# A fused conditional feed-forward with 16-bit quantisation: order of the piece maxima, of the product maximum, and the first output codes

**Trace summary.** One profiled execution on the slowest core, in us unless ns is written; L12 is line 12 of the kernel. 1 busy time (PEld: TensorE's weight loads), 2 busy tenths in 40 slices (PEclk: granted clock), 3 DMA queues, 4 the chain that ended last, 5 costly groups with the idle time before them and its releaser, 6 DMA issues.

```text
span 1000.9 us, 13508 instructions
## 1 busy us (share of the span) xinstructions
PE 901.5 (90%) x4904; PEld 487.6 (49%) x4904; DVE 647.9 (65%) x739; ACT 451.1 (45%) x474; POOL 4.0 (0%) x17
## 2 busy tenths in 40 slices
PE   6999998999999999999999999970019999999998
PEld 5999993444444444444444444430004444444443
DVE  0355778746556555367787879679967788766511
ACT  1112341343334333488888884218865444444100
POOL 0000000000000000000000000000000000000000
PEclk9999999999999999999999999995559999999999
DMA  8998864323352222589999635999987799978221
GB/s 281 375 379 299 296 213 158 126 95 126 126 224 108 100 104 94 221 304 373 381 356 350 246 130 200 393 422 381 418 345 259 281 342 349 346 280 327 84 84 63
DMA packets 68054, 251.23 MB, mean 251 GB/s; under 512 B 6002, under 2 KB 6002, under 8 KB 68018
## 3 DMA queue, kind: packets, MB, share of 16 engines
q1 hardware_dynamic: 58642, 200.30, 55.0%
q10 hardware_dynamic: 9376, 50.48, 12.3%
HBM read 177.09 MB, written 73.66 MB: 251 GB/s over the span
## 4 chain that ended last, share of the span: by engine, by line
PE 76%; DMA 9%; DVE 7%; ACT 3%; issue 3%; DVEq 0%; POOL 0%; SPq 0%; ACTq 0%; POOLq 0%
PE bank L679 13%; PE bank L678 13%; PE bank L677 13%; PE bank L627 11%; PE bank L718 6%; PE bank L719 6%; PE bank L720 6%; DMA back_ring<-product_scratch 4%; DMA up_ring<-up_scratch 4%; DVE act_codes L1030 2%; PE wt_bank L638 1%; ACT umag L580 1%; PE bank L615 1%; DMA x_ring<-in_x_dram 1%; PE bias_bank L719 1%
## 5 line engine op out<-in xcount | busy, mean ns | idle before, releaser
L501 ACT ACTIVATE stage<-bank 128x512 f32<-128x512 f32 x192 | 110.0, 593 | 208.7 <-PE bank L679 157.4
L718 PE MATMUL bank<-wt_down,o_even 128*128 128x512 f16 x192 | 73.9, 385 | 76.9 <-DVE o_even L1100 76.9
L677 PE MATMUL bank<-xq_head,wt_gate 128*128 (+1 forms) x336 | 127.9, 381 | 4.3 <-DVE xq_head L878 4.3
L679 PE MATMUL bank<-xq_head,wt_gate 128*128 (+1 forms) x336 | 128.1, 381 | 0.0
L678 PE MATMUL bank<-xq_head,wt_gate 128*128 (+1 forms) x336 | 128.0, 381 | 0.0
L677 PE MATMUL bank<-xq_head,wt_up 128*128 x336 | 127.3, 379 | 0.0
L678 PE MATMUL bank<-xq_head,wt_up 128*128 x336 | 127.3, 379 | 0.0
L679 PE MATMUL bank<-xq_head,wt_up 128*128 x336 | 127.3, 379 | 0.0
L891 DVE TENSOR_REDUCE tile_max<-stage 128x1 f32<-128x1536 f32 (+1 forms) x62 | 108.4, 1748 | 25.4 <-ACT stage L501 25.4
L627 PE MATMUL bank<-xt,w_ring 128*128 128x128 f32 x1024 | 121.7, 278 | 2.2 <-ACT xt L454 2.2
L627 PEld LDWEIGHTS bank<-xt,w_ring 128*128 128x128 f32 x1024 | 118.9, 195 | 2.4 <-ACT xt L454 2.4
(11 more groups left out here) (152 smaller groups left out, 1311.6 us busy)
## 6 DMA issues: line engine op xcount, KB each, us to landing
w_ring<-in_L_cond_W_dram SPq DMA_DIRECT2D x32, 1024.0 KB, 7.4
gate_scratch<-stage ACTq DMA_DIRECT2D x32, 768.0 KB, 3.3
gate_ring<-gate_scratch SPq DMA_DIRECT2D x32, 768.0 KB, 6.9
up_scratch<-stage ACTq DMA_DIRECT2D x32, 768.0 KB, 7.1
up_again<-up_scratch SPq DMA_DIRECT2D x32, 768.0 KB, 5.5
gate_again<-gate_scratch SPq DMA_DIRECT2D x32, 768.0 KB, 7.2
up_ring<-up_scratch SPq DMA_DIRECT2D x30, 768.0 KB, 9.7
product_scratch<-prod_ring SPq DMA_DIRECT2D x19, 768.0 KB, 5.6
```

The costliest lines, as they stand in the source:

```text
L501: nc.scalar.activation(stage[:, q % 2, n % PIECE_TILES, :], psum[n % BANKS][:, :], ACT.Copy)\
L677: nc.tensor.matmul(bank[:, :], w_hi, x_hi, start=(k == 0), stop=False)
L679: mm = nc.tensor.matmul(bank[:, :], w_lo, x_hi, start=False, stop=(k == KH - 1))
L718: nc.tensor.matmul(bank, o_hi, wt_down[:, 0, k, :], start=(k == 0), stop=False)
```

**Timings so far.**

| | before |
|---|---|
| median of 3 runs (lowest to highest) | 1001.27 us (1000.76 to 1002.22) |
| the profiled execution | 1002.87 us, its span 1000.9 us |
| TensorE busy | 901.5 us (90%) |
| VectorE busy | 647.9 us (65%) |
| ScalarE busy | 451.1 us (45%) |
| chain that ended last, by engine | PE 76%, DMA 9%, DVE 7%, ACT 3%, issue 3% |
| TensorE busy in 580 to 630, 630 to 670, 670 to 746 us | 50.0, 39.17, 0.0 us |
| mean busy share of the DMA engines in 580 to 630, 630 to 670, 670 to 735 us | 0.46, 1.01, 0.96 |
| granted clock of TensorE in 735 to 746, 746 to 780, 780 to 990 us | 0.50, 0.92, 1.00 |

**Reference program.**

```python
def act_qdq(x):
    qmax = 2.0 ** (ACT_BITS - 1) - 1.0
    scale = jnp.maximum(jnp.max(jnp.abs(x)) / qmax, 1e-12)
    return jnp.clip(jnp.round(x / scale), -qmax - 1.0, qmax) * scale
...
    out = jnp.einsum('bsd,bdh->bsh', x, selected_W) + selected_b[:, None, :]
...
    x = act_qdq(x)
    up = act_qdq(x @ lpbq_dequant(w_up).T)
    gate = act_qdq(x @ lpbq_dequant(w_gate).T)
    sig = fixed_qdq_u16(jax.nn.sigmoid(gate))
    gate = act_qdq(gate * sig)
    o = act_qdq(gate * up)
    return o @ lpbq_dequant(w_down).T
...
    x = x + _L0_ffn_ref(_L0_cond_ref(x, itok_B_0_63, L0_cond_W, L0_cond_b), L0_ffn_w_gate, L0_ffn_w_up, L0_ffn_w_down)
```

**Change tried.** Four things are changed. In the stretch of the up matmuls VectorE takes the maximum of a piece as soon as the piece's third tile has been copied, and a gate step `max_step` stands one tile behind the tile at which ScalarE makes its sigmoid; the code magnitude of every third step is made by ScalarE and the others by VectorE, there one step ahead of use. The number of product codes per quarter of a chunk (`PASS2`) is shifted to fit. In the product maximum the pieces are taken in the order 30, 31, 2 to 29, 0, 1; up pieces 0 and 1 stay in the ring and are not read again, and the first two gate pieces are read while the last maxima run. The first piece of output codes is made tile by tile, each tile with its own semaphore count, TensorE takes the tiles one by one for all four batches, and the factor k_y is made after the first codes.

```diff
@@ -32,8 +32,9 @@
 AHEAD = 6
-PASS2 = {5: (0, 0, 2, 5), 6: (5, 4, 4, 4), 7: (4, 3, 1, 0)}
+PASS2 = {5: (0, 0, 3, 4), 6: (4, 4, 4, 4), 7: (4, 4, 1, 0)}
 MSLOTS = 4
+ACT_MAG = 3
@@ -106,10 +107,10 @@
         o_odd_tail = place("o_odd_tail", 0, [Q // 2, 2, PIECE_TILES, CHUNK], f16)
-        up_again = place("up_again", R, [2, PIECE], f32)
-        gate_again = place("gate_again", R + 12 * K, [2, PIECE], f32)
-        ocode = place("ocode", R + 24 * K, [2, PIECE], i16)
-        sgn = place("sgn", R + 30 * K, [2, PIECE], i16)
+        gate_odd = place("gate_odd", R, [PIECE], f32)
+        ocode = place("ocode", R + 6 * K, [2, PIECE], i16)
+        sgn = place("sgn", R + 12 * K, [2, PIECE], i16)
+        gate_even = place("gate_even", R + 30 * K, [PIECE], f32)
         x_res = place("x_res", R + 36 * K, [2, H], f32)
@@ -159,9 +160,21 @@
-        def up_slot(n):
-
-            return (n + AHEAD - 1) % AHEAD
+        def up_slot(p):
+
+            return (p + AHEAD - 1) % AHEAD
+
+        def max_piece(k):
+
+            return (k - 2) % PIECES if k < 2 else k if k < PIECES - 2 else k - PIECES + 2
+
+        def up_again(q):
+
+            return up_ring[:, up_slot(PIECES - 4 + q % 2), :]
+
+        def gate_again(q):
+
+            return (gate_odd if q % 2 else gate_even)[:, :]
@@ -172,6 +185,14 @@
+
+        def mag_by_act(j):
+
+            return j % ACT_MAG == 0
+
+        def mags_to(j):
+
+            return sum(mag_by_act(i) == mag_by_act(j) for i in range(j + 1))
@@ -240,7 +261,9 @@
         y_out_done = [sem(f"y_out_done{n}") for n in range(2)]
+        ky_made = sem("ky_made")
         out_done, y_made, piece_used = sem("out_done"), sem("y_made"), sem("piece_used")
+        third_coded, third_high, third_ready = sem("third_coded"), sem("third_high"), sem("third_ready")
@@ -362,29 +385,32 @@
-            for n in range(PIECES - 2):
-                if n < AHEAD:
-                    sp.wait_ge(act_made, PIECES - AHEAD + n + 1)
+            for p in range(PIECES - 2):
+                n = max_piece(p + 2)
+                if p < AHEAD:
+                    sp.wait_ge(act_made, PIECES - AHEAD + p + 1)
                 else:
-                    sp.wait_ge(umag_made, 2 + n - AHEAD + 1)
+                    sp.wait_ge(umag_made, 2 + p - AHEAD + 1)
                 sp.wait_ge(stage_out[n % Q % 2], stored(n, 1))
-                sp.dma_start(up_ring[:, up_slot(n), :], piece_rows(up_dram, n)).then_inc(up_in[up_slot(n)], 16)
-
+                sp.dma_start(up_ring[:, up_slot(p), :], piece_rows(up_dram, n)).then_inc(up_in[up_slot(p)], 16)
+
+
+            def load_gate_again(n, q):
+                sp.dma_start(gate_again(q), piece_rows(gate_dram, n)).then_inc(gate_again_in[q % 2], 16)
             def load_again(n, q):
-                sp.dma_start(up_again[:, q % 2, :], piece_rows(up_dram, n)).then_inc(up_again_in[q % 2], 16)
-                sp.dma_start(gate_again[:, q % 2, :], piece_rows(gate_dram, n)).then_inc(gate_again_in[q % 2], 16)
+                sp.dma_start(up_again(q), piece_rows(up_dram, n)).then_inc(up_again_in[q % 2], 16)
+                load_gate_again(n, q)
...
             for n in range(2):
+                sp.wait_ge(umag_made, PIECES - AHEAD + n + 1)
+                load_gate_again(n, n)
+            for n in range(2):
                 sp.wait_ge(stage_out[n], 16 * PIECES)
-            sp.wait_ge(umag_made, PIECES - 1)
-            load_again(0, 0)
-            sp.wait_ge(umag_made, PIECES)
-            load_again(1, 1)
             for q in range(2):
@@ -535,7 +561,8 @@
                 if j >= 2:
-                    act.wait_ge(mag_vector if j % 2 else mag_scalar, j // 2)
+                    act.wait_ge(sig_made, j - 1)
+                    act.wait_ge(mag_scalar if mag_by_act(j - 2) else mag_vector, mags_to(j - 2))
                 nc.scalar.activation(code[:, j % 2, :], gate_ring[:, j % RING, :], ACT.Copy, scale=k_g)\
@@ -562,7 +589,7 @@
                         sigmoid(j)
-                        if j % 2 == 0:
+                        if mag_by_act(j):
                             code_magnitude(j)
@@ -589,11 +616,12 @@
                         act.wait_ge(signed_made, Q * i + q - 1)
-                    nc.scalar.activation(sgn[:, q % 2, :], gate_again[:, q % 2, :], ACT.Sign).then_inc(sgn_made, 1)
-                    act.wait_ge(up_again_in[q % 2], 32 * i + (16 if q < 2 else 32))
+                    nc.scalar.activation(sgn[:, q % 2, :], gate_again(q), ACT.Sign).then_inc(sgn_made, 1)
+                    if not first or q >= 2:
+                        act.wait_ge(up_again_in[q % 2], 32 * i + (0 if q < 2 else 16))
                     if not first or q >= 2:
                         act.wait_ge(o_ready, Q * i + q - 1)
-                    nc.scalar.activation(ocode[:, q % 2, :], up_again[:, q % 2, :], ACT.Copy, scale=k_u)\
+                    nc.scalar.activation(ocode[:, q % 2, :], up_again(q), ACT.Copy, scale=k_u)\
                         .then_inc(ucode_made, 1)
@@ -706,18 +734,30 @@
+            def down_tile(h, q, r, t):
+                k, bank = PIECE_TILES * q + t, down_bank(h, r)
+                o_hi, o_lo = (o_slot(h, q)[:, part, t, r * P:(r + 1) * P] for part in range(2))
+                nc.tensor.matmul(bank, o_hi, wt_down[:, 0, k, :], start=(k == 0), stop=False)
+                nc.tensor.matmul(bank, o_hi, wt_down[:, 1, k, :], start=False, stop=False)
+                return nc.tensor.matmul(bank, o_lo, wt_down[:, 0, k, :], start=False, stop=(k == NT - 1))
+
+            def first_piece():
+                for t in range(PIECE_TILES):
+                    if t < PIECE_TILES - 1:
+                        pe.wait_ge(third_ready, t + 1)
+                    else:
+                        pe.wait_ge(o_ready, 1)
+                    for r in range(BPC):
+                        mm = down_tile(0, 0, r, t)
+                mm.then_inc(piece_used, 1)
+
...
                         pe.wait_ge(y_made, BPC * (i - 2) + r + 1)
-                    bank = down_bank(h, r)
                     for t in range(PIECE_TILES):
-                        k = PIECE_TILES * q + t
-                        o_hi, o_lo = (o_slot(h, q)[:, part, t, r * P:(r + 1) * P] for part in range(2))
-                        nc.tensor.matmul(bank, o_hi, wt_down[:, 0, k, :], start=(k == 0), stop=False)
-                        nc.tensor.matmul(bank, o_hi, wt_down[:, 1, k, :], start=False, stop=False)
-                        mm = nc.tensor.matmul(bank, o_lo, wt_down[:, 0, k, :], start=False, stop=(k == NT - 1))
+                        mm = down_tile(h, q, r, t)
                     if q == Q - 1:
@@ -726,7 +766,10 @@
                 for q in range(Q):
-                    down_quarter(h, h, q, True)
+                    if h == 0 and q == 0:
+                        first_piece()
+                    else:
+                        down_quarter(h, h, q, True)
             with pe.Fori(1, CHUNKS // 2) as pair:
@@ -991,7 +1034,7 @@
                 V.tensor_scalar(cmag[:, j % 2, :], code[:, j % 2, :], -1.0, None, ALU.mult).then_inc(neg_made, 1)
-                dve.wait_ge(neg_made, j // 2 + 1)
+                dve.wait_ge(neg_made, mags_to(j))
                 V.tensor_tensor(cmag[:, j % 2, :], code[:, j % 2, :], cmag[:, j % 2, :], ALU.max).then_inc(mag_vector, 1)
@@ -1001,9 +1044,9 @@
                     .then_inc(sigq_made, 1)
-                if j % 2:
-                    code_magnitude(j)
-                dve.wait_ge(mag_vector if j % 2 else mag_scalar, j // 2 + 1)
+                if j + 1 < PIECES and not mag_by_act(j + 1):
+                    code_magnitude(j + 1)
+                dve.wait_ge(mag_scalar if mag_by_act(j) else mag_vector, mags_to(j))
                 dve.wait_ge(sigq_made, j + 1)
@@ -1030,23 +1073,29 @@
             j = m = 0
+            waiting = 0
             for c in range(CHUNKS):
-                for q in range(Q):
-                    for _ in range(min(due(PASS1[c], q, Q), PIECES - j)):
+                for n in range(NT):
+                    q = n // PIECE_TILES
+                    if n % PIECE_TILES == PIECE_TILES - 1:
+                        for _ in range(PASS2[c][q] if c in PASS2 else 0):
+                            act_step(m)
+                            m += 1
+                        if c == CHUNKS - 1 and q == Q - 1:
+                            last_piece_max(1)
+                        else:
+                            piece_max(c, q, 1)
+                    if waiting:
                         max_step(j)
                         j += 1
+                        waiting = 0
                         if j == PIECES:
...
                             dve.wait_ge(scale_ready, R_ACT)
-                    for _ in range(PASS2[c][q] if c in PASS2 else 0):
-                        act_step(m)
-                        m += 1
-                    if c == CHUNKS - 1 and q == Q - 1:
-                        last_piece_max(1)
-                    else:
```

(34 more changed lines are left out.)

**Estimate beforehand.** TensorE stands still from 669.2 to 746.0 us and the down matmuls then run without a gap, so the end moves with their first. Gains 4.7 + 4.0 + 0.25 + 2.0 - 0.2 = 10.8 us give 990.5 us, range 986.5 to 995.

**After the run.** The edit saved 0.88% of the run time.

The changed kernel took 992.54 us (median, 992.43 to 993.44) against 1001.59 us for the kernel before beside it: ratio 0.9912, 95% interval 0.9895 to 0.9929. Timed again, side by side with the kernel before, it took 990.68 against 1002.21 us, ratio 0.9885 (0.9866 to 0.9903).

The account below looks back on a forecast made before the run.

Parts of the forecast that it names:

- Gate products: Up matmuls: magnitudes a step ahead, a third on ScalarE, 5 to 5.3 us a step; last product 8 to 10 us earlier.
- Product codes and last up maximum: End of up matmuls: reloads start about 10 us earlier, last code before 669, last maximum at 670.5 to 671; gain 4.7 us.
- Product maxima at the same pace: Between up and down matmuls: the 32 product maxima keep their pace; no gain or loss counted.
- The wait for the first gate piece: Opening before the down matmuls: the 4.36 us wait for gate piece 0 goes, about 4.0 us of it won.
- k_y and the first piece by tiles: Opening: k_y behind gives 0.25 us; codes before the first down matmul become one third, about 1.35 us, gain 2.0 us.
- The second piece: Start of down matmuls: second piece there about when TensorE finishes the first; 0.2 us taken off.
- The named way to a slower kernel: Gate products: VectorE falls behind, stage buffers free late, TensorE stalls 12 us or more, about 1004 us; slower 0.04.

**Why the prediction was right.**

The forecast was a gain of 10.8 us, 990.5 us in a range of 986.5 to 995. Measured were 992.54 us (ratio to before 0.9912, interval 0.9895 to 0.9929) and, timed again, 990.68 us (0.9885, interval 0.9866 to 0.9903). The main cause is that TensorE's pause between the up and the down matmuls shrinks from 76.9 to 66.7 us in the traces (65.1 in a second trace of the change). From the first down matmul to the end it is 254.9 us before and 254.8 after, so what the pause loses the kernel gains. Two halves make it: the parts in the up matmuls alone gained 4.9 us (ratio 0.9951, interval 0.9932 to 0.9969), the parts in the product maxima and the opening alone 4.8 us (0.9952, interval 0.9935 to 0.997). Nothing shows that one helps the other, at a precision of about 1.8 us each.

- **Gate products.** Forecast: the last product 8 to 10 us earlier, since ScalarE no longer waits for VectorE's magnitudes. It starts at 601.4 instead of 609.0 us, 7.6 earlier, a little under the stated 8: the step was right in kind and slightly over-sized. ScalarE's waits for a magnitude fell from 19.4 us in all to 0.5. A gate step took 5.46 us on average against 5.74 before; 5 to 5.3 had been estimated. The magnitudes carry it, and the new order of piece maxima and gate steps took part of it back: with the old order but the new magnitudes the last product came 178.9 us after the first up matmul, in the change 180.9 us and before 188.6 us. That whole kernel took 992.56 us, against 990.68 us of the change beside it. With the new order but the old magnitudes the last product started at 621.7 us and the kernel took 1011.27 us, 20.6 more than the change beside it. The direction had been expected, with 3 to 5 us; why it is so much was seen only in the trace, where VectorE and ScalarE each wait for what the other does next.
- **Product codes and last up maximum.** Forecast: the last code before 669 us, the last maximum at 670.5 to 671, a gain of 4.7. It ended at 670.6 instead of 675.5 us. From the last up matmul to the first magnitude for the product maxima there are now 3.25 us (8.23 before), 5.0 less, and that stretch is 3.3 us in all seven traces that have the new magnitudes. In it stand only the last copy, its maximum and the scale. Not all of the 8.2 us was fixed: with the opening changed and the up stretch as before it was 6.5 us.
- **Product maxima at the same pace.** In the two traces this step cost 1.0 us (57.6 before, 58.7 after). The second trace of the same changed kernel has 57.2 us, and all ten traces lie between 57.1 and 58.7 us, so this is scatter and not a term. The DMA engines are busy there at 0.93 to 0.99 of the time, but their transfers started earlier too and did not hold the earlier start back.
- **The wait for the first gate piece.** Forecast: of ScalarE's wait of 4.36 us for gate piece 0, 4.0 us won. In the pair of traces 3.9 us went. With pieces 0 and 1 of up and gate read after the last maxima, as before, the stretch from the maxima to the first down matmul is 8.7 instead of 4.7 us, so 4.0.
- **k_y and the first piece by tiles.** Forecast: 0.25 us for making the factor k_y behind the first codes, and 2.0 us for handing the first piece to TensorE in three tiles, with 1.35 us for the first tile. The tile took 1.5 us (0.75, 0.29 and 0.42), and the whole piece 1.82, 0.56 and 0.96 us, where the forecast read 0.57 and 0.97. From the first of these operations to the first down matmul the pair of traces has 1.9 us less, and 0.4 us less just ahead of it, where k_y stood. With the piece made whole and k_y ahead of it the stretch was 6.9 us, 2.1 longer for both together. In the whole time that run (ratio 0.9912) could not be told from the change, but letting TensorE wait for all three tiles cost 3.3 us side by side, with 2.9 us more in the stretch and 1.0 us less behind the first down matmul. The Trainium skill, "VectorE: DVE Perf Modes", section on the TRN2 errata, says that an operation from SBUF pays a fixed extra latency, so many small tiles pay it each; the trace agrees that there is a fixed cost: three thirds of the first operation take 2.24 us where the whole took 1.82.
- **The second piece.** I took off 0.2 us because TensorE might wait for it. It was ready at 745.9 us, about when TensorE was through the first piece (746.3); in three other traces, where TensorE had got its full clock sooner, it waited 0.5 to 0.8 us for it. So starting the first piece earlier still should gain little; no run tried it.

The range had to carry one thing more, the scatter of a single run. The up matmuls, ahead of which nothing is changed, begin anywhere from 419.4 to 422.7 us. The first down matmuls, after the pause, run at half clock (a granted clock of 0.50, so 1.2 of 2.4 GHz), and 6 to 14 of them do so from trace to trace, each 0.21 us longer. The Trainium skill, "TensorE: Matmul & The Clock Gate", Part 1, says that the number of slow matmuls at a start varies between runs of one kernel, and the traces agree: the changed kernel had 12 in one trace and 7 in the other. Together these two are enough for 2.1 us in the trace not to show between medians of separate comparisons.

The named way to a slower kernel, VectorE falling behind until stage buffers come free late, did not come about: in the change TensorE waits for no bank in the up matmuls. It does come about with the new order and the old magnitudes, where TensorE waited 8.8 us for a bank and the up matmuls ended 11.2 us later. There it was not VectorE's larger share that did it, but each engine waiting for the other.

What stays open: which part of the new magnitudes gave the gain, making them a step ahead or giving VectorE two thirds of them instead of half, since no run separates the two. Whether the new order and counts are worth anything is not shown either (992.56 against 990.68 us, overlapping intervals, and 0.6 us in the pause).

**What to carry to other kernels.**

When two engines hand buffers to each other, look for the operation of one for which the other waits each turn, and make it a step ahead: here that, together with a new share between the engines, was worth all of the gain seen in the up matmuls, while reordering alone turned short waits into a loop in which each engine stands before the other's next item. Ahead of a long stretch in which one engine is the limit, everything between the last barrier and its first instruction counts in full: keep the first inputs on chip, start with the smallest piece that can be worked on, and put side computations behind it. Judge a part of 2 us by the interval between two events in the trace, and confirm it with a variant timed side by side that makes it larger, not by medians of separate comparisons.

**What the runs showed of the hardware.**

Cutting three VectorE operations of 1.82, 0.56 and 0.96 us into thirds gave 0.75, 0.29 and 0.42 us, so about 0.1 to 0.15 us more for each than a third. The half clock after the pause of 65 to 77 us lasted for 6 to 14 matmuls of 0.43 us start to start, against 0.22 us at full clock, in kernels whose down matmuls are the same; two traces of one kernel had 12 and 7.
